# Layer norms and weight loads begun a stage early, ternary weights through 16-bit integers, and a wide attention core with transposed scores

### Which function is being tuned?

```python
x = x + _L0_xattn_ref(_layernorm(x), ctx_512, ...)   # 16 heads over the context, rotary 384-wide queries
x = x + _L0_attn_ref(_layernorm(x), ...)             # 16 heads of 32, biased
x = x + _L0_ffn_ref(_layernorm(x), ...)              # ternary weights, 8-bit rows, hidden 2048, inner layer norm
x = x + _L1_xattn_ref(_layernorm(x), ctx_512, ...)   # 16 heads of 32, causal
x = x + _L1_attn_ref(_layernorm(x), ...)             # 16 query heads of 128, 4 key heads, rotary
x = x + _L1_ffn_ref(_layernorm(x), ...)              # ternary weights, 8-bit rows, hidden 2048
...
def weight_quant(w):
    scale = 1.0 / jnp.clip(jnp.mean(jnp.abs(w)), EPS, None)
    return jnp.clip(jnp.round(w * scale), -1.0, 1.0) / scale
```

### What was edited?

Statistics are aggregated tile by tile, and the root comes from integer and Newton steps on VectorE in place of ScalarE's square root. Most of the roots and two or three normalised rows of a sublayer are made in the stage before it, ahead of the last residual (HN gets three buffers); GpSimd clears the key buffer only after the norms. Weights of the next sublayer are loaded in the stage before. The sums of absolute weights of both feed-forwards move to ScalarE in the queries stage; in the output stages VectorE alone makes the ternary pieces, one per step, by a write to 16-bit integers and a clip to 16-bit floats, and four pieces are kept in SBUF. The wide core computes its scores transposed, with keys as weights, turns them with VectorE's block transposes, and has GpSimd subtract the maximum and normalise. The last feed-forward writes its hidden rows as 16-bit integers, then 16-bit floats, and transposes those. In the biased feed-forward the output bias is added on GpSimd.

```diff
-        def tile_stats(dve, t, added):
-            dve.wait_ge(added, t + 1)
+        def tile_stats(dve, use, t, ready, value):
+            dve.wait_ge(ready, value)
             dve.bn_stats(stats[:, t, :], X[:, t, :]).then_inc(ln_stat, 1)
+            dve.wait_ge(ln_stat, use * NT + t + 1)
+            dve.bn_aggr(meanvar[:, t, :], stats[:, t, :]).then_inc(ln_agg, 1)
+        def newton_root(c, v, y, a):
+            dve = c.eng
+            c.step(dve.tensor_scalar(a.bitcast(I32), v.bitcast(I32), 1, None, ALU.logical_shift_right))
+            c.join()
+            c.step(dve.tensor_scalar(y.bitcast(I32), a.bitcast(I32), -1.0, 1597463007.0, ALU.mult, ALU.add))
+            c.join()
+            for three in (3.0, 12.0, 768.0):
+                c.step(dve.tensor_tensor(a, y, y, ALU.mult))
+                c.join()
+                c.step(dve.tensor_tensor(a, a, v, ALU.mult))
+                c.join()
+                c.step(dve.scalar_tensor_tensor(y, a, three, y, ALU.subtract, ALU.mult))
+                c.join()
+            c.step(dve.tensor_scalar(y, y, -1.0 / 8192.0, None, ALU.mult))
+            c.join()
+        def ln_roots(dve, use, lo, hi):
             c = Chain(dve, ln_dve, ln_count[0])
+            v = veps[:, lo:hi]
+            dve.wait_ge(ln_agg, use * NT + hi)
+            c.step(dve.tensor_scalar(v, meanvar[:, lo:hi, 1], EPS, None, ALU.add))
+            c.join()
+            newton_root(c, v, rstd[:, lo:hi], rough[:, lo:hi])
+            ln_count[0] = c.n
+        def ln_rows(dve, use, t, quantise=None):
+            c = Chain(dve, ln_dve, ln_count[0])
+            n, rows = use * NT + t, HN[:, t % AHEAD, :]
+            if n >= AHEAD:
+                dve.wait_ge(ln_turn, n - AHEAD + 1)
+            norm = dve.tensor_scalar(rows, X[:, t, :], meanvar[:, t, 0:1], rstd[:, t:t + 1], ALU.subtract, ALU.mult)
+            if quantise is None:
+                norm.then_inc(ln_norm, 1)
+                return
+            c.step(norm)
+            c.join()
+            quantise_rows(c, rows, xmax[:, t:t + 1], xinv[:, t:t + 1], xscale[:, t:t + 1], xdeq[:, t:t + 1], quantise
+                          ).then_inc(ln_norm, 1)
+            ln_count[0] = c.n
+        early_roots = (0, 7, 6, 7, 6, 7)
+        early_rows = (0, 3, 0, 3, 3, 2)
+        def ln_early(dve, use, quantise=None):
+            ln_roots(dve, use, 0, early_roots[use])
+            for t in range(early_rows[use]):
+                ln_rows(dve, use, t, quantise)
+        def ln_vector(dve, use, quantise=None, low=None):
...
+                    tile_stats(dve, 0, t, x_in[t // 2], 16)
+                ln_roots(dve, 0, 0, NT)
+                for t in range(2):
+                    ln_rows(dve, 0, t)
+            first = early_rows[use] or 2
+            for t in range(first, NT):
+                if low:
+                    low(t - first)
+                if use and t == first + 2:
+                    ln_roots(dve, use, early_roots[use], NT)
+                ln_rows(dve, use, t, quantise)
             if low:
-                low(NT - 2)
-                low(NT - 1)
-            ln_count[0] = c.n
+                for t in range(NT - first, NT):
+                    low(t)
...
+                    def absolutes(n):
+                        act.wait_ge(piece_in, 16 * (n + 1))
+                        if n:
+                            act.wait_ge(abs_done, n)
+                        act.activation(piece[:, :], piece[:, :], ACT.Abs,
+                                       accum_out=wsum[:, n // FP, n % FP:n % FP + 1]).then_inc(abs_done, 1)
...
                     for h in range(H):
+                        absolutes(h)
                         copy_q(h, 1)
...
+                SLOTS = FP if kept is None else FP // 2
...
+                whole = tern[:, 1, :].bitcast(I16)
...
+                STORED = range(FP if kept is not None else 0, PAIR)
...
-                ABS_AT = {4: (0, 1), 5: (2, 3), 10: (4, 5), 11: (6, 7)}
-                TOTAL_AT = {6: 0, 12: 1}
-                ROUND_AT = {6: (0, 1), 7: (2, 3), 12: (4, 5), 13: (6, 7)}
-                TERN_AT = {7: (0, 1), 8: (2, 3), 13: (4, 5), 14: (6, 7)}
+                TOTAL_AT, MEANS_AT, TERN_AT = 2, 3, {6 + m: m for m in range(PAIR)}
...
-                            i = TOTAL_AT[n]
-                            pe.wait_ge(abs_done, FP * (i + 1))
-                            pe.matmul(PS[:, SUM_BANK, i * FP:(i + 1) * FP], ones[:, :], wsum[:, i, :],
+                        if n == TOTAL_AT and first == 0:
+                            pe.wait_ge(abs_done, FW * FP)
+                            pe.matmul(PS[:, SUM_BANK, 0:FW * FP], ones[:, 0:1].broadcast_to([P, P]), wsum[:, :, :].rearrange("p i k -> p (i k)"),
                                       start=True, stop=True).then_inc(total_done, 1)
...
+                    def ternaries(n):
+                        i, k = first + n // FP, n % SLOTS
+                        dve.wait_ge(raw_in[k], 16 * (n // SLOTS + 1))
+                        if n:
+                            dve.wait_ge(tern_done, n)
+                        dve.tensor_scalar(whole[:, :], raw[:, k, :], wscale[:, i:i + 1], 1.0, ALU.mult, ALU.min
                                           ).then_inc(round_done, 1)
+                        dve.wait_ge(round_done, n + 1)
+                        if n not in STORED:
+                            dve.tensor_scalar(kept[:, n, :], whole[:, :], -1.0, None, ALU.max).then_inc(tern_done, 1)
+                            return
+                        if n > STORED[0]:
+                            dve.wait_ge(tern_out, 16 * (n - STORED[0]))
+                        dve.tensor_scalar(tern[:, 0, :], whole[:, :], -1.0, None, ALU.max).then_inc(tern_done, 1)
...
                     in_turn(head, part_low_)
+                    ln_early(dve, use, quantise)
                     residual(NT - 1)
-                    tile_stats(dve, NT - 1, added)
...
                 @block.gpsimd
                 def _(pool):
+                    pool.wait_ge(ln_norm, (use + 1) * NT)
                     for c in range(DC):
                         pool.memset(kd[:, c].rearrange("p b k -> p (b k)"), 0.0).then_inc(kd_clear, 1)
...
+                    if ahead is not None:
+                        w1, w1_in = ahead
+                        sp.dma_start(flat_pieces(w1), ternary[0].rearrange("n p k -> p n k")).then_inc(w1_in, 16)
...
-                        if t:
-                            tile_stats(dve, t - 1, added)
+                        tile_stats(dve, use + 1, t, added, t + 1)
+                        if t == NT - 3:
+                            ln_early(dve, use + 1)
...
+                    def shift(t):
+                        pool.wait_ge(max_done, t + 1)
+                        if t >= 3:
+                            pool.wait_ge(turn_done, t - 2)
+                        pool.tensor_tensor(slots(prob[:, t % 3, :]), slots(comp[:, t % 2, :]),
+                                           per_slot(smx[:, t % 3, :]), ALU.subtract).then_inc(shift_done, 1)
+                    def norm(t):
+                        pool.wait_ge(inv_done, t + 1)
+                        pool.tensor_tensor(slots(prob[:, t % 3, :]), slots(prob[:, t % 3, :]),
+                                           per_slot(sinv[:, t % 3, :]), ALU.mult).then_inc(norm_done, 1)
+                    for j in range(2):
+                        pool.memset(probsT[:, j].rearrange("p h k -> p (h k)"), 0.0).then_inc(clear_done, 1)
+                    in_steps((3, shift), (2, norm))
...
+                            pe.wait_ge(comp_done, t - 1)
+                        for g in range(G):
+                            for i in range(BPT):
+                                b, lo = t * BPT + i, i * S
+                                last = pe.matmul(PS[lo:lo + S, SCORE_RING[t % 2], g * P:(g + 1) * P],
+                                                 kT[:, g, b * S:(b + 1) * S], qT[:, g, b, :], start=True, stop=True)
+                        last.then_inc(score_done, 1)
...
                         for g in range(G):
-                            n = G * t + g
-                            if t:
-                                pe.wait_ge(o_copied, n - G + 1)
-                            last = pe.matmul(
-                                PS[:, PV_BANKS[g], :], v[:, t, g * P:(g + 1) * P],
-                                sm["probsT"][:, t % 2, g * GH:(g + 1) * GH, :].rearrange("p h q -> p (h q)"),
-                                start=True, stop=True)
-                            last.then_inc(sm["pv_done"] if g == G - 1 else o_done, 1)
-                    steps((2, score), (0, value), (1, lambda t: sm["turn"](pe, t)))
+                            if g < 2 and t >= 2:
+                                pe.wait_ge(o_vector, 2 * (t - 2) + g + 1)
+                            if g >= 2 and t >= 1:
+                                pe.wait_ge(o_scalar, 2 * (t - 1) + g - 1)
```

(189 more changed lines are left out.)

426 lines of the change are left out of this document (93 added, 333 removed).

### What does the profiler show before the change?

The page is one execution under the profiler, slowest core; times in us unless marked ns, Lnnn a source line. Parts: engine busy times, 40 slices in busy tenths (PEclk is TensorE's granted clock), DMA queues, the critical chain, the costliest instruction groups (busy, mean ns, idle before and its releaser), DMA issues. The chain is left out here.

```text
span 1377.5 us, 16825 instructions
## 1 busy us (share of the span) xinstructions
PE 1179.5 (86%) x6129; PEld 840.8 (61%) x6129; DVE 861.2 (63%) x1538; ACT 708.1 (51%) x1235; POOL 400.7 (29%) x398
## 2 busy tenths in 40 slices
PE   5999999499999997697747885957899999799799
PEld 4666666277775775475524442645688887477455
DVE  5767676178886366533757997356675436555566
ACT  2444444277776463451636773655555324655363
POOL 0878787565540001502400004042255310000000
PEclk9999999799999999799978986989899979999899
DMA  3111110420000342100050001000221030043301
GB/s 104 44 43 49 43 49 29 145 79 28 28 9 1 122 183 89 80 0 31 2 187 20 1 1 61 1 32 1 78 53 48 8 122 1 4 182 151 153 8 54
DMA packets 35345, 80.04 MB, mean 58 GB/s; under 512 B 3390, under 2 KB 18046, under 8 KB 32126
## 3 DMA queue, kind: packets, MB, share of 16 engines
q1 hardware_dynamic: 35262, 78.96, 16.2%
HBM read 68.46 MB, written 10.49 MB: 57 GB/s over the span
## 5 line engine op out<-in xcount | busy, mean ns | idle before, releaser
L552 POOL TENSOR_TENSOR roped<-roped,turned 128x512 f32<-128x512 f32 x96 | 122.2, 1295 | 82.4 <-DVE turned L516 77.7
L1224 POOL MEMSET BIG<- 128x4096 f32 x8 | 28.4, 3591 | 272.1 <-POOLq L2432 136.5
L516 DVE TENSOR_TENSOR roped<-PS,rope_q_sb 128x512 f32<-128x512 f32 x96 | 65.5, 683 | 24.3 <-PE PS L137 24.2
L260 PE MATMUL PS<-ident,HN 128*128 128x128 f32 x160 | 34.3, 362 | 51.4 <-DVE HN L205 39.8
L752 ACT ACTIVATE probs<-PS,nmax 128x257 f32<-128x257 f32 x128 | 59.1, 475 | 27.9 <-DVE nmax L793 27.9
L701 PE MATMUL PS<-kT,BIG 128*128 128x257 f32 x256 | 64.0, 395 | 2.9 <-ACT probs L752 1.5
L260 PEld LDWEIGHTS PS<-ident,HN 128*128 128x128 f32 x160 | 25.3, 186 | 66.8 <-DVE HN L205 34.8
L135 PE MATMUL PS<-wa_HT,wa_wqk 128*128 128x512 f32 x160 | 63.1, 394 | 1.6 <-DVE wa_HT_low L226 1.6
L137 PE MATMUL PS<-wa_HT,wa_wqk_low 128*128 128x512 f32 x160 | 62.7, 392 | 0.0
L136 PE MATMUL PS<-wa_HT_low,wa_wqk 128*128 128x512 f32 x160 | 62.7, 392 | 0.0
L793 DVE TENSOR_REDUCE nmax<-PS 128x1 f32<-128x257 f32 x128 | 46.7, 412 | 24.1 <-PE PS L701 23.9
(11 more groups left out here) (312 smaller groups left out, 3379.2 us busy)
## 6 DMA issues: line engine op xcount, KB each, us to landing
wo<-in_ffw SPq DMA_DIRECT2D x8, 1024.0 KB, 7.9
f_w<-ternary SPq DMA_DIRECT2D x4, 2048.0 KB, 11.4
wa_wo<-in_ffw SPq DMA_DIRECT2D x8, 1024.0 KB, 8.3
wa_raw<-in_wqk SPq DMA_DIRECT2D x20, 256.0 KB, 2.7
wq_raw<-in_wq SPq DMA_DIRECT2D x16, 256.0 KB, 2.7
kv<-in_ctx SPq DMA_DIRECT2D x32, 128.0 KB, 2.0
wo<-in_wo SPq DMA_DIRECT2D x1, 4096.0 KB, 16.9
ternary<-wv SPq DMA_DIRECT2D x8, 512.0 KB, 2.8
```

The source lines that it names most:

```text
L260: last = pe.transpose(PS[:, banks[t % 2], c * P:(c + 1) * P], HN[:, t % 2, c * P:(c + 1) * P], ident[:, :])
L516: return dve.tensor_tensor(by_position(dst[:, m, half(j)]), by_position(src), table(k, m), ALU.mult)
L552: return pool.tensor_tensor(kept, kept, turned[:, m, half(j)], ALU.add)
```

### How fast was the old version?

| what | value |
|---|---|
| time, median of 3 runs | 1382.73 us (1379.16 to 1385.16) |
| profiled execution: own time, span | 1379.6 us, 1377.5 us |
| TensorE matmuls, busy | 1179.5 us, 86% of the span |
| VectorE, ScalarE, GpSimd busy | 861.2, 708.1, 400.7 us |
| queries (50 to 225 us): TensorE and ScalarE busy in each 25 us | 25.00 us, and 9.89 to 11.78 us |
| granted TensorE clock, 550 to 575 us (first joint) | 0.58 of full speed |
| narrow attention scores, L1447, 32 columns of weights, 128 moving, x256 | 10.5 us busy |
| narrow cross attention, two tiles' value products begin | 949.90 and 955.29 us |
| wide core: last projection matmul to first output matmul | 1105 to 1191 us |
| VectorE in the biased feed-forward (750 to 825 us), busy in each 25 us | 23.69 to 23.92 us |
| last feed-forward, 16 up or down matmuls; one tile of the down part | 3.45 us; 5.2 us |
| absolute sum of 128x2048, ScalarE, L960 | 1873 ns |

### What was predicted before the run?

TensorE was taken to bound most stages, losing time at the joints and in the wide core. 37 (joints) + 4 (clock) + 10 (output stages) + 25 (wide core) + 6 (last feed-forward) = 82 us, so 1301 us; expected 1300, between 1272 and 1328.

### Faster or slower?

Run time went down by 4.2%.

The changed kernel takes 1322.24 us (median of 3 runs, 1321.86 to 1323.07). Its ratio to the kernel before is 0.9576, with a 95% interval of 0.9552 to 0.9600. Its profiled execution has a span of 1320.5 us, 57.0 us shorter than the one before.

What follows compares the result with a forecast made beforehand.

Steps and rivals of the forecast that it cites:

- VectorE at the narrow joints: First joint: three normalisations took 7.67 us against 0.55 elsewhere while GpSimd cleared the key buffer; clearing would start after the norms.
- The joints as a whole: Five joints where TensorE waits 64 us: 37 us gone, and 4 us more from the clock.
- 37 us off TensorE's waits: Five joints: later clearing, roots and three rows before the last residual, and weights loaded a stage earlier take 37 us.
- 4 us on the clock: Behind the joints: shorter gaps leave fewer matmuls at the lower granted clock, 4 us more gone.
- The wide core: Wide core, 86 us: cheaper score matmuls, turns leave TensorE; narrow core's chain sets pace, 5.4 us a tile; about 25 us go.
- The output stages: Two output stages: absolute sums go to the queries, integer rounding halves pieces per step; about 10 us of waits go.
- The last feed-forward's transposes: Last feed-forward: 16-bit transposes save about 1 us a tile, VectorE gets a pass more; 6 us.
- The way to the other side that was named: Queries: sixteen absolute passes of 1.9 us delay TensorE (30 us), GpSimd's passes slow VectorE elsewhere; then 1395 us, slower 0.02.

### Why the direction and the range held, and the sum was too large

The forecast was 1300 us (1272 to 1328) by a sum of 82 us; 60 us came, 57 us in the profiled executions, which are cut into stages here. The mechanisms were mostly there, their sizes were not. The main cause of the measured gain is three places in which TensorE had stood or been overloaded: the projections of the two narrow attentions (23.6 us less), the wide core (20.7 us less) and the two output stages (14.1 us less). The two feed-forwards became another 11 us shorter, and 12.5 us were given back in the queries, the two attending stages of the narrow attentions and the wide projections. A joint is the stretch from the last matmul of one stage to the first product of the next; the five joints meant here are those where a layer norm stands.

**VectorE at the narrow joints.** The prediction had seen VectorE's steps slow while GpSimd cleared the key buffer, and counted on a gain from clearing it later. That is shown: with the clearing alone moved behind the norms, steps of 2.82 and 2.56 us take 0.17 us and the two projection stages lose 15.4 us, of the 23.6 us that the whole change takes from them. The kernel as a whole went to 0.9908 of the time before (0.9885 to 0.9932). The Trainium skill, SBUF — State Buffer, section "Who interferes with whom", says that VectorE in a two-port mode and GpSimd block each other for a whole instruction and that `tensor_scalar` can enter such a mode; the trace agrees, since `tensor_scalar` steps waited, while `tensor_tensor` steps of the same size took 0.17 us in the same stretch.

**The joints as a whole: 41 us forecast, 27 us measured.** This is the largest miss; the 27 us are what all stages gave but the queries, the first core, the output stages and the wide core. The prediction took 37 us off TensorE's waits by late clearing, early rows and early loads together, without a price for each, and put 4 us on the clock. The five joints by themselves became 34.5 us shorter, 57.0 in place of 91.5 us (23.5 to 11.5, 17.8 to 12.3, 27.2 to 15.0, 12.4 to 14.3 and 10.6 to 3.9 us), so that the 37 us were nearly met. What the prediction put at nothing is what was lost behind them, chiefly 5.3 us in the two attending stages. And early rows are the smaller part, against 15.4 us for the late clearing: made early, the roots and rows are worth only 7 to 9 us, for with them put back into their own stages the kernel took 1329.72 us, in place of 1322.24. Most of that is one joint, the last feed-forward's, 6.7 us. At two other joints something second stood just behind the rows: a load that the change still issues behind the barrier. At the wide projections ScalarE splits weights before it copies rows, and the weights were not there. With the splits of the changed kernel moved behind four copies, that stage lost 3.7 us in the profile and the kernel took 1318.20 us. At the biased feed-forward, where the change makes roots early but no row, ScalarE waits for the first bias in the same way, as its timeline in the changed kernel shows (start us, us, what, count, and in brackets the idle time before it and what ended it):

```profile
697.45 1.91 ACT L2187 ACTIVATE f_b_parts<-f_b 65x2048 fp32r<-65x2048 f32 x1 [13.24 <-DMA f_b<-in_b]
699.27 0.80 ACT L2146 ACTIVATE HN<-HN,f_magic,xscale 128x512 f32<-128x512 f32 x1
```

VectorE had finished the first row's scale at 694.2 us there, so about 5 us stayed; moving this load was not tried.

The roots of the last rows cost time too. They are a second chain of 13 small steps behind the barrier, which takes 2.5 us for two columns, as the first takes 2.6 us for eight at the kernel's start. TensorE waits behind it at the wide projections, and for 2.46 us in the same way at the first joint:

```profile
946.30 0.16 DVE L195 TENSOR_SCALAR veps<-meanvar 128x2 f32<-128x2 f32 x1
...
948.66 0.17 DVE L188 TENSOR_SCALAR rstd<-rstd 128x2 f32<-128x2 f32 x1
948.86 0.55 DVE L206 TENSOR_SCALAR HN<-X,meanvar,rstd 128x512 f32<-128x512 f32 x1
949.32 0.68 DVE L252 TENSOR_TENSOR wa_HT_low<-PS,wa_HT 128x512 fp32r<-128x512 f32 x1
```

```profile
950.16 1.09 PE L285 MATMUL PS<-ident,HN 128*128 128x128 f32 x4 [2.55 <-DVE wa_HT_low L252]
```

**The wide core: 25 us forecast, 20.7 us measured.** The picture was right: the prediction gave the new core some 12 us of filling and then 5.4 us for each of eight tiles, and value products begin 12.4 us after the stage before and follow at 5.4 us a tile (1098.6 to 1141.9 us for eight). The term was too large because the 86 us it started from ran from a matmul well before the end of the last projection. From that end to the first output matmul it was 82.0 us, and is 61.4 us now, as the forecast's 61. With the score operands alone exchanged in the kernel before (the softmax behind takes them as they are, so that kernel leaves out the attention asked for), the core lost 13.1 us, and TensorE then waited 13.4 us for probabilities, so the new chain behind the scores is worth the other 7.6 us. The Trainium skill, TensorEngine Tiling (Array Packing), section "When to Use Tiling", names this exchange for a moving side of 32 columns, with four column tiles at once; the trace agrees, 256 score matmuls went from 35.8 to 8.4 us.

**The output stages: 10 us forecast, 14.1 us measured.** The prediction said that TensorE's waits for low parts behind ternary work go when rounding to integers halves the pieces per step. In the kernel before VectorE rounded four pieces in two of TensorE's steps, 484.2 to 497.6 us, and TensorE's waits of 1.35 and 1.55 us stand at the ends of those steps:

```profile
490.50 0.47 PE L932 MATMUL PS<-xo_w,xo_part 128*128 128x512 f32 x1 [1.35 <-DVE xo_part_low L981]
...
497.74 0.47 PE L932 MATMUL PS<-xo_w,xo_part 128*128 128x512 f32 x1 [1.55 <-DVE xo_part_low L981]
```

With one piece per step these waits are gone, 11.5 us in the two stages; TensorE is busy 2.6 us less besides. The integers have no part in it: with three 32-bit passes of about 1.25 us for each piece, still one per step, the kernel took 1322.33 us. Whether the absolute sums, taken off ScalarE there, gave any of it by themselves was not tried; no wait of TensorE in the kernel before is put down to them.

**The last feed-forward's transposes: 6 us forecast, nothing measured.** The prediction gave shorter transposes about 1 us a tile. Before, TensorE took 5.2 us a tile in the down part. The extra pass of 0.69 us makes VectorE the slower engine there, as one tile in its timeline shows, from one reduction to the next 5.59 us:

```profile
1298.62 2.28 DVE L262 TENSOR_REDUCE xmax<-BIG 128x1 f32<-128x2048 f32 x1
...
1301.61 1.29 DVE L1951 TENSOR_SCALAR f_whole<-BIG,xscale 128x2048 int16<-128x2048 f32 x1
1302.93 0.69 DVE L1953 CAST BIG<-f_whole 128x2048 bf16<-128x2048 int16 x1
1303.54 0.75 DVE L1943 SCALAR_TENSOR_TENSOR X<-PS,f_deq,X 128x512 f32<-128x512 f32 x1
1304.21 2.28 DVE L262 TENSOR_REDUCE xmax<-BIG 128x1 f32<-128x2048 f32 x1
```

TensorE waits for it at each tile:

```profile
1303.69 1.07 PE L1884 MATMUL PS<-f_ident_b,BIG 128*128 128x128 bf16 x16 [1.07 <-DVE BIG L1953]
```

Without that wait TensorE's tile would be 4.5 us, so the transposes save 0.7 us and not 1, and VectorE, at 4.9 us a tile without the extra pass, was only 0.3 us behind TensorE. With the hidden rows put back to 32 bits the kernel took 1323.54 us, its ratio to the kernel before 0.9600 (0.9584 to 0.9616) against 0.9576 (0.9552 to 0.9600). The 6.1 us that this stage lost come with the early norms: with them put back it takes 89.4 us, 88.7 before the change.

**The queries: nothing forecast, 5.0 us lost.** The way to the other side that was named, 1.9 us for each of sixteen absolute passes, did not come: from the first product of the first head to that of the last, 211.7 us passed, 209.8 before. Another 2.1 us were lost ahead of the first product, at 23.1 in place of 21.0 us, and 1 us at the end. Of the 2.1 us, the first normalised rows, behind a chain of 13 small steps in place of a square root on ScalarE, explain 0.7 (TensorE's first transpose begins at 14.72 in place of 14.03 us). The rest goes with the new order of VectorE's steps: the third row is now normalised behind the first low part, which waits for ScalarE, at 17.08 in place of 15.16 us.

In sum the forecast missed 14 us at the joints and behind them, 6 in the last feed-forward, 5 in the queries and 4 in the wide core, and had 4 too few in the output stages: 25 us.

### What carries over to other kernels?

A wait shows what came last, not what stands just behind it. Before a joint's wait is booked as a gain, each engine's first step behind the barrier should be looked up, with the load that it needs. A pass traded between two engines is worth only as much as the distance to the next slowest engine: per tile TensorE gave 0.7 us and VectorE, 0.3 us away from being slowest, took 0.69 us. A chain of small dependent steps costs the same for two columns as for eight, so splitting it pays it twice. And a small vector step that takes 15 times its usual time is worth a look at what GpSimd does in that stretch.

### What did the runs show of the hardware?

GpSimd's clearing of 128x4096 floats (four in a row, 14.19 us) held VectorE's `tensor_scalar` steps of 8 elements a row for 2.82 and 2.56 us, and not the `tensor_tensor` and reciprocal steps between them (0.17 to 0.20 us), though these too ran while the clearing went on: the form of an instruction, not its size, decided whether it waited.
